# Attention scores: main queries as row tiles of 32 rows, on two strips that alternate between two PSUM banks

### Which function is being tuned?

```python
def heads(t): return t.reshape(b, s, H, hd).transpose(0, 2, 1, 3)   # H = 8, hd = 16, s = 169
q1 = heads(x @ Q1_w.T); k1 = heads(x @ K1_w.T + K1_b)
q2 = heads(x @ Q2_w.T); k2 = heads(x @ K2_w.T + K2_b)
v = heads(x @ V_w.T)
a1 = softmax(einsum('bhqd,bhkd->bhqk', q1, k1) / hd ** 0.5)
a2 = softmax(einsum('bhqd,bhkd->bhqk', q2, k2) / hd ** 0.5)
lam = exp(lambda_q1 * lambda_k1) - exp(lambda_q2 * lambda_k2) + 0.2
o = einsum('bhqk,bhkd->bhqd', a1 - lam * a2, v)
```

### What was edited?

The main queries are no longer spread into eight masked copies of all 128 rows. GpSimd makes two copies instead (`qp`), one with the even heads and one with the odd heads (a mask called `parity`). Two neighbouring heads share a strip of 32 rows, so a score matmul of a main slot reads 32 partitions of `qp` and of the keys. The tail slots keep the masked form. Units of main slots now have two slots instead of three; two units, on two strips and two banks, form a pair whose matmuls are issued alternately. There are five pairs per image (four of main slots, one of tails), and the reciprocals and the combination run in three stages of 4, 4 and 3 slots instead of four steps of 3, 3, 3 and 2. The order of the steps on every engine is written anew. The diff, cut to its core:

```diff
-UNIT = 3
-STEPS = -(-SLOTS // UNIT)
+STAGES = (range(0, 4), range(4, 8), range(8, SLOTS))
+GROUPS = 5
+UNITS = 2 * GROUPS
 FLIPS = -(-SLOTS // 2)
 PVS = HP // 2 + 1
-def slots_of(j):
-    return range(UNIT * j, min(UNIT * j + UNIT, SLOTS))
+def units_of(p):
+    if p == GROUPS - 1:
+        return [(2 * p + a, a, (8, 9, 10)) for a in range(A)]
+    a, j = p % 2, 2 * (p // 2)
+    return [(2 * p + i, a, (2 * (j + i), 2 * (j + i) + 1)) for i in range(2)]
...
-        qm = [sb(f"qm{u}", [128, A, SLOTS, 128]) for u in range(2)]
+        qp = [sb(f"qp{u}", [128, 2, A, KA]) for u in range(2)]
+        qm = [sb(f"qm{u}", [128, A, len(TAILS), 128]) for u in range(2)]
-        prob = sb("prob", [128, STEPS, A, UNIT, NT])
+        prob = sb("prob", [128, A, SLOTS, NT])
...
+        def bank_of(n, u):
+            return bs[(n + UNITS * u) % 4]
...
+                for o in range(2):
+                    ins = pool.tensor_tensor(qp[u][:, o, :, :], qf[u][:, :, 0:KA],
+                                             parity[:, o:o + 1].unsqueeze(2).broadcast_to([128, A, KA]), ALU.mult)
+                ins.then_inc(s_qp, 1)
                 for a in range(A):
-                    pool.tensor_tensor(qm[u][:, a, 0:H, :], qf[u][:, a, 0:KA].unsqueeze(1).broadcast_to([128, H, KA]),
-                                       hmask[:, :].unsqueeze(2).broadcast_to([128, H, KA]), ALU.mult)
...
-            def scale_tails(b, j):
-                wait_count(pool, s_fac, STEPS, b, j + 1, met=s_const)
-                for s, t in enumerate(slots_of(j)):
-                    if t >= H:
-                        pool.tensor_scalar(prob[:, j, 1, s, :], prob[:, j, 1, s, :], rcp[:, 1, t:t + 1], 1.0,
-                                           ALU.mult, ALU.mult).then_inc(s_sc, 1)
+            def scale_tails(b):
+                wait_count(pool, s_fac, NS, b, NS, met=s_const)
+                for t in STAGES[-1]:
+                    pool.tensor_scalar(prob[:, 1, t, :], prob[:, 1, t, :], rcp[:, 1, t:t + 1], 1.0,
+                                       ALU.mult, ALU.mult).then_inc(s_sc, 1)
             def body(b, i, u):
                 more = not (isinstance(b, int) and b + 2 >= B)
-                scale_tails(b, 2)
                 if more:
                     fetch(b + 2, u)
-                scale_tails(b, 3)
+                    spread(b + 2, u)
                 widen(b)
+                scale_tails(b)
                 if more:
-                    spread(b + 2, u)
                     wrap(b + 2, u)
...
-            def score(b, u, j):
-                if j == 0:
+            def score(b, u, p):
+                if p == 0:
+                    wait_count(pe, s_qp, 1, b, 1)
+                    wait_count(pe, s_kt, 1, b, 1)
+                if p == GROUPS - 1:
                     wait_count(pe, s_qm, 1, b, 1)
-                    wait_count(pe, s_kt, 1, b, 1)
-                for a in range(A):
-                    n = A * j + a
-                    wait_count(pe, s_p, UNITS, b, n - 3)
-                    for s, t in enumerate(slots_of(j)):
+                wait_count(pe, s_p, UNITS, b, 2 * p - 2)
+                pair = units_of(p)
+                for s in range(len(pair[0][2])):
+                    for n, a, slots in pair:
+                        t = slots[s]
                         k0 = 0 if t % 2 else KB
-                        ins = pe.matmul(bs[n % 4][:, s * NT:(s + 1) * NT], qm[u][:, a, t, :], kf[u][:, a, k0:k0 + NT],
-                                        start=True, stop=True)
-                    ins.then_inc(s_s, 1)
-            def turn(b, j):
-                done = min(SLOTS, UNIT * (j + 1))
-                for k in range(FLIPS):
-                    if not UNIT * j < min(2 * k + 2, SLOTS) <= done:
-                        continue
-                    wait_count(pe, s_comb, STEPS, b, j + 1)
+                        if t < H:
+                            strip = slice(32 * (t // 2), 32 * (t // 2) + 32)
+                            q, k = qp[u][strip, t % 2, a, :], kf[u][strip, a, k0:k0 + NT]
+                        else:
+                            q, k = qm[u][:, a, t - H, :], kf[u][:, a, k0:k0 + NT]
+                        ins = pe.matmul(bank_of(n, u)[:, s * NT:(s + 1) * NT], q, k, start=True, stop=True)
+                        if s == len(slots) - 1:
+                            ins.then_inc(s_s, 1)
+            def turn(b, ks):
+                for k in ks:
+                    wait_count(pe, s_comb, NS, b, min(k // 2, 2) + 1)
...
                 score(b, u, 2)
                 if past:
-                    turn(b - 1, 3)
+                    turn(b - 1, (4, 5))
                     weigh(b - 1, 1 - u, 2)
+                score(b, u, 3)
                 if left > 1:
                     values(b + 1, 1 - u)
-                score(b, u, 3)
-                turn(b, 0)
                 if past:
                     weigh(b - 1, 1 - u, HP)
+                score(b, u, 4)
+                turn(b, (0, 1))
+                if left > 2:
+                    queries(b + 2, u)
                 if left > 1:
                     score(b + 1, 1 - u, 0)
+                weigh(b, u, 0)
+                turn(b, (2, 3))
                 if left > 2:
-                    queries(b + 2, u)
-                turn(b, 1)
+                    keys(b + 2, u)
                 if left > 1:
                     score(b + 1, 1 - u, 1)
-                if left > 2:
-                    keys(b + 2, u)
-                turn(b, 2)
-                weigh(b, u, 0)
...
-            def exps(b, j):
-                wait_count(act, s_comb, STEPS, b - 1, j + 1)
-                for a in range(A):
-                    n = A * j + a
+            def exps(b, u, p):
+                wait_count(act, s_comb, NS, b - 1, p // 2 + 1)
+                for n, a, slots in units_of(p):
                     wait_count(act, s_mx, UNITS, b, n + 1)
-                    for s, t in enumerate(slots_of(j)):
-                        ins = act.activation(prob[:, j, a, s, :], bs[n % 4][:, s * NT:(s + 1) * NT], ACT.Exp,
+                    for s, t in enumerate(slots):
+                        ins = act.activation(prob[:, a, t, :], bank_of(n, u)[:, s * NT:(s + 1) * NT], ACT.Exp,
                                              bias=nmax[:, a, t:t + 1], accum_out=rsum[:, a, t:t + 1])
                     ins.then_inc(s_p, 1)
...
-                exps(b, 1)
-                if not (isinstance(b, int) and b == 0):
+                past = not (isinstance(b, int) and b == 0)
+                exps(b, u, 1)
+                if past:
+                    evict(b - 1, (2, 3))
+                exps(b, u, 2)
+                if past:
                     evict(b - 1, (4, 5))
-                exps(b, 2)
-                evict(b, (0,))
                 if left > 1:
                     values(b + 1, 1 - u)
-                exps(b, 3)
+                exps(b, u, 3)
                 if left > 2:
                     queries(b + 2, u)
-                evict(b, (1, 2))
-                if left > 1:
-                    exps(b + 1, 0)
+                evict(b, (0, 1))
+                exps(b, u, 4)
                 if left > 2:
                     keys(b + 2, u)
-                evict(b, (3,))
+                if left > 1:
+                    exps(b + 1, 1 - u, 0)
...
-            def reduce(b, j, a):
-                m, n = len(slots_of(j)), A * j + a
-                wait_count(dve, s_s, UNITS, b, n + 1)
-                dve.tensor_reduce(nmax[:, a, UNIT * j:UNIT * j + m],
-                                  bs[n % 4][:, 0:m * NT].rearrange("p (s n) -> p s n", n=NT),
-                                  AX.X, ALU.max, negate=True).then_inc(s_mx, 1)
-            def invert(b, j):
-                wait_count(dve, s_p, UNITS, b, A * (j + 1))
-                wait_count(dve, s_ix, 1, b - 1, 1)
-                cols = slice(UNIT * j, UNIT * j + len(slots_of(j)))
+            def reduce(b, u, p):
+                for n, a, slots in units_of(p):
+                    m = len(slots)
+                    wait_count(dve, s_s, UNITS, b, n + 1)
+                    dve.tensor_reduce(nmax[:, a, slots[0]:slots[-1] + 1],
+                                      bank_of(n, u)[:, 0:m * NT].rearrange("p (s n) -> p s n", n=NT),
+                                      AX.X, ALU.max, negate=True).then_inc(s_mx, 1)
+            def invert(b, q):
+                cols = slice(STAGES[q][0], STAGES[q][-1] + 1)
+                wait_count(dve, s_p, UNITS, b, min(4 * q + 4, UNITS))
+                if q == 0:
+                    wait_count(dve, s_ix, 1, b - 1, 1)
                 dve.reciprocal(rcp[:, :, cols], rsum[:, :, cols]).then_inc(s_rcp, 1)
-            def times_lambda(b, j):
-                cols = slice(UNIT * j, UNIT * j + len(slots_of(j)))
-                wait_count(dve, s_rcp, STEPS, b, j + 1)
+                wait_count(dve, s_rcp, NS, b, q + 1)
```

(105 more changed lines are left out.)

### What does the profiler show before the change?

The page is one execution under the profiler, slowest core; times in us unless marked ns, Lnnn a source line. Parts: engine busy times, 40 slices in busy tenths (PEclk is TensorE's granted clock), DMA queues, the critical chain, the costliest instruction groups (busy, mean ns, idle before and its releaser), DMA issues. The chain is left out here.

```text
span 1866.8 us, 46387 instructions
## 1 busy us (share of the span) xinstructions
PE 1386.2 (74%) x11735; PEld 1247.9 (67%) x11735; DVE 1337.2 (72%) x4496; ACT 1161.1 (62%) x4619; POOL 1100.4 (59%) x1466
## 2 busy tenths in 40 slices
PE   4876759999999999999999995433334049999600
PEld 3776748998999989898989894433233048888500
DVE  4998937888888888888888886766665513333177
ACT  3566547999999999999999994222111036766400
POOL 2454345656565656565656561487787747777534
PEclk8998968999999999999999998555555569999855
DMA  4101000000000000000000002011111223333276
GB/s 147 60 31 31 1 8 2 1 0 0 0 0 0 0 0 0 0 0 0 0 0 0 0 0 97 18 35 36 37 35 37 61 55 101 102 94 100 69 180 163
DMA packets 70146, 70.10 MB, mean 38 GB/s; under 512 B 12597, under 2 KB 60810, under 8 KB 69952
## 3 DMA queue, kind: packets, MB, share of 16 engines
q1 hardware_dynamic: 46616, 41.57, 8.3%
q0 software_dynamic: 12544, 22.29, 4.0%
q10 hardware_dynamic: 10920, 5.54, 1.2%
HBM read 40.43 MB, written 29.88 MB: 38 GB/s over the span
## 5 line engine op out<-in xcount | busy, mean ns | idle before, releaser
L860 ACT ACTIVATE a_prob<-a_bs,a_nmax 128x169 f32<-128x169 f32 x1408 | 549.1, 436 | 54.6 <-DVE a_nmax L916 54.6
L730 PE MATMUL a_bs<-a_kf,a_qm 128*128 128x169 f32 x2816 | 467.6, 314 | 0.3 <-ACT a_prob L860 0.3
L730 PEld LDWEIGHTS a_bs<-a_kf,a_qm 128*128 128x128 f32 x2816 | 409.0, 190 | 30.4 <-issue 26.9
L949 DVE SCALAR_TENSOR_TENSOR a_att<-a_prob,a_rcp 128x169 f32<-128x169 f32 x704 | 357.6, 560 | 65.1 <-POOL a_prob L674 42.5
L860 ACT ACTIVATION_READ_ACCUMULATOR a_prob<-a_bs,a_nmax 128x1 f32 x1408 | 341.5, 243 | 0.0
L916 DVE TENSOR_REDUCE a_nmax<-a_bs 128x3 f32<-128x507 f32 (+1 forms) x512 | 319.5, 624 | 13.2 <-PE a_bs L730 13.2
L674 POOL TENSOR_SCALAR a_prob<-a_prob,a_rcp 128x169 f32<-128x169 f32 x192 | 76.7, 408 | 347.5 <-DVE a_rcp L929 347.5
L1138 POOL DMA_INDIRECT routed_rows<-r_rows,r_slot x208 | 221.8, 1066 | 72.7 <-issue 71.2
L650 POOL TENSOR_TENSOR a_qm<-a_qf,a_hmask 128x1024 f32<-128x1024 f32 x128 | 253.2, 1978 | 2.5 <-ACT a_qf L834 2.5
L1553 DVE COPY e_wc<-k_weights 128x512 f32 x184 | 80.6, 438 | 197.7 <-PE e_yp L1503 117.4
L1570 POOL DMA_INDIRECT expert_rows<-e_ys,e_xin x184 | 180.6, 981 | 67.6 <-issue 37.4
(11 more groups left out here) (189 smaller groups left out, 2698.1 us busy)
## 6 DMA issues: line engine op xcount, KB each, us to landing
e_xin<-routed_rows SPq DMA_DIRECT2D x184, 64.5 KB, 1.8
c_yin<-expert_rows SPq DMA_DIRECT2D x8, 1352.0 KB
t_raw_p<-in_x_dram SPq DMA_DIRECT2D x16, 338.0 KB
out_dram<-c_res ACTq DMA_DIRECT2D x8, 676.0 KB
t_raw_d<-in_x_dram SPq DMA_DIRECT2D x16, 312.0 KB
k_weights<-in_w_dram SPq DMA_DIRECT2D x1, 4096.0 KB, 12.0
routed_rows<-r_rows,r_slot POOLq DMA_INDIRECT x208, 2.4
expert_rows<-e_ys,e_xin POOLq DMA_INDIRECT x184, 2.2
```

Source lines behind the costliest of these rows:

```text
L730: ins = pe.matmul(bs[n % 4][:, s * NT:(s + 1) * NT], qm[u][:, a, t, :], kf[u][:, a, k0:k0 + NT], start=True, stop=True)
L860: ins = act.activation(prob[:, j, a, s, :], bs[n % 4][:, s * NT:(s + 1) * NT], ACT.Exp, bias=nmax[:, a, t:t + 1], accum_out=rsum[:, a, t:t ...
L949: ins = dve.scalar_tensor_tensor(out=att[:, t // 2, at:at + NT], in0=scaled, scalar=factor, in1=plain, op0=ALU.mult, op1=ALU.add)
```

### What were the times without the change?

| what | before |
|---|---|
| time, median of 3 runs | 1871.61 us (1866.74 to 1874.51) |
| profiled execution: its own time / its span | 1868.82 us / 1866.8 us |
| busy, whole span: TensorE matmul / weight load | 74% / 67% |
| busy, whole span: VectorE / ScalarE / GpSimd | 72% / 62% / 59% |
| window 340 to 940 us (attention), granted TensorE clock | 1.00 |

### Faster or slower?

New time over old: 1.242, so slower.

The changed kernel takes 2325.47 us (median of 4 runs, 2321.89 to 2329.55) against 1873.06 us before (4 runs): a ratio of 1.242, 95% interval 1.239 to 1.244. It is 452 us slower. The attention accounts for it: an image takes 20.5 us there (468 strip records in 300 us, 32 to an image), against 13.3 us before, and 64 x 7.2 = 461 us, about the whole difference.

The account below looks back on a forecast made before the run. ScalarE's unchanged 12.2 us per image was to bound the kernel: at most 73 us gained, about 16 us returned as waits, so 1871.6 - 57 = 1815 us, 8 times in 10 between 1793 and 1845 us.

Parts of the forecast that it names:

- TensorE sets the pace: Attention before the change: TensorE has no idle time, an image takes 13.3 us, and ScalarE idles 1.14 us per image.
- the new floor: Attention after the change: ScalarE's unchanged work, 12.2 us per image, limits the gain to at most 73 us.
- a score record falls from 165 to about 90 ns: TensorE's main scores on 32-row strips: 32 of 44 records get cheaper, 2.4 us less per image, leaving 10.9 us.
- the ratio that products on column strips had shown: TensorE: value products alternating between two column strips cost 79 ns, full-array transposes of the same 128 columns 148 ns.
- VectorE is relieved: Attention: with two masked GpSimd copies of 1.99 us each gone, VectorE regains up to 3.7 us per image.
- 0.2 to 0.3 us of waits per image: ScalarE's waits left by the new order of steps in attention, returning about 16 us of the possible gain.
- strongest way to a slower end: TensorE idles in every image, half clock a third of the time: 14.5 us per image, about 1950 us; slower: 0.09.

### Why was the prediction wrong?

The main cause: the new order of the steps makes TensorE and ScalarE wait for each other in turn. With the whole change but its strips, all score matmuls on full rows, the kernel took 2109.7 us, 239 us more than before, at a granted clock of 0.99. The strips then added 216 us, to 2325.5 us, although each of their matmuls is shorter, since the clock fell to 0.75. With two steps moved and the strips kept (TensorE's second set of transposes put behind the next scores, their evictions put ahead of a set of exponentials), 371 of the 452 us came back (1954.8 us, one run), and the clock was 0.97. On full rows, where the clock hardly changed, the same two moves were worth 157 us (2109.7 to 1952.9 us). So the waits that these two steps cause are 157 of the first 239 us, and the second cost, the clock's, needs them as well.

- Predicted: TensorE sets the pace, ScalarE is close behind, and its own work of 12.2 us per image is the new floor. The work was right. It was 12.4 us per image after, but the image took 20.5 us, against 13.3 us before.
- Predicted: a score record falls from 165 to about 90 ns, by the ratio that products on column strips had shown. Right in kind, 105 ns at full clock (0.84 us for eight). Alternating the strips was not what did it: issued strip by strip, a pair took 0.85 us and the kernel 2322.2 us. The Trainium skill, page "TensorE: Matmul & The Clock Gate", section "Why this matters for your kernels", holds that one matmul with 32 rows takes as long as one with 128 and that the gain is the tiles' concurrency. The trace agrees on the first: in useless products of 128 columns, put into the gaps, 8 records on all rows took 1.16 us and 10 took 1.38 us, 0.11 us more for each, so that 14 would take 1.82 us (an estimate), and 14 on one strip alone took 1.82 us. How the pair of strips gains its time, no run here separates.
- Predicted: VectorE is relieved. Right. Its busy time per image fell from 11.7 us to 301.62/600 x 20.5 = 10.3 us, 1.4 us where up to 3.7 us had been named, and the combinations fell from 560 to 419 ns on average over the whole program.
- Predicted: the new order leaves 0.2 to 0.3 us of waits per image, since each pair of banks is refilled while ScalarE works on the other pair. This step failed. ScalarE idled (600 - 362.17)/600 x 20.5 = 8.1 us per image, and 4.7 us with full rows at nearly full clock ((600 - 435.62)/600 x 17.0, an image taking 300/565 x 32 = 17.0 us). With the strips and the two steps moved it idled 2.4 us ((600 - 502.13)/600 x 14.5). The argument looked at the score banks alone. The chain that closed ran through other buffers: TensorE's transposes of one stage stood ahead of the next scores and waited 1.26 us for VectorE; their evictions by ScalarE stood behind a set of exponentials; TensorE's next transposes waited 1.07 us for these evictions; and behind them stood, on TensorE, a pair of scores, the value projections of the next image and the last value product, on which ScalarE's eviction of the values waited 4.6 us. A pair gives ScalarE four exponentials at a pitch of 0.38 us, 1.5 us of work, where a step of the kernel before gave six, 2.3 us; so less work covers each such wait. That the smaller units alone are at fault was not shown; that the place of two steps is, was, though not which of the two.
- Predicted as the strongest way to a slower end: the clock falls once TensorE idles. It fell, for half of each image and not the third assumed. With strips the kernel took 216 us more than with full rows, where the prediction had put the whole slower end at 1950 us, 78 us over the kernel before. But idle time is only part of it. With useless products on all rows in TensorE's gaps the clock was 1.00 and the kernel 255 us faster (2070.6 us); with useless products on 32 rows in the same gaps it was 0.92, and each time it fell there, TensorE had been without idle time for 7 us. The strips of the change with two steps moved, so that TensorE waits less, kept 0.97. So both count: waits, and work on few rows, which held the clock less well than work on all rows. How the chip weighs them is left open.

What strips can be worth here is little: with the two steps moved, strips and full rows took 1954.8 us (one run) and 1952.9 us. The Trainium skill, page "TensorEngine Tiling (Array Packing)", section "PSUM Bottleneck", warns that tiling speeds up TensorE but not the emptying of its banks. The trace agrees as far as it goes: ScalarE's 12 us per image are untouched, and it still waits for about 1.2 us each at the values' and the queries' evictions (24.3/20 and 24.4/21). With strips these two waits are all of ScalarE's idle time, 2.4 us per image against 1.1 us before the change, and 64 times the difference is about the 80 us by which the kernel stays above the one before. What it would take to remove them was not tried.

### What carries over to other kernels?

When a change rewrites the order of steps on engines that run fixed lists, a sum of busy times is no forecast: follow one full round through every buffer, not only the one that the change is about, and ask of each engine what stands behind a step that can wait. Put work that waits for a slow neighbour behind work that is ready. And a matmul made cheaper on an engine that then waits can cost its clock (here 0.99 with full rows, 0.75 with strips, in the same order of steps): look at the granted clock by parts of the round before adding up the gain.

### What did the runs show of the hardware?

- Useless matmuls on all rows made the kernel faster: 12 more products per image, 2325.5 to 2070.6 us, clock 0.75 to 1.00.
- The clock can fall while TensorE is busy all the time, if much of that is 32-row work: with 32-row products in the gaps it went from 1.00 to 0.50 after 7.00 of 7.00 us busy. In the changed kernel itself, where it was at the lower level for half of each image, no single wait of TensorE in the image shown was longer than 1.55 us.
- Strip matmuls took 105 ns a record in pairs of strips, whether alternating (0.84 us for eight) or strip by strip (0.85 us), against 164 to 177 ns for full rows in the same kernel otherwise (1.31 to 1.41 us for eight), all at full clock. One strip alone gave nothing: 14 products of 128 columns in 1.82 us, as on all rows by the estimate above.
